# A transformer layer with a mixture of experts: three routing groups over one pool of blocks

### What does this kernel compute?

```python
h = _layernorm(x) * (1 + ca) + sa
x = x + ga * attention(h)                     # Wq, Wk, Wv, Wo with biases
h = _layernorm(x) * (1 + cb) + sb
xf = h.reshape(-1, 128)
logits = xf @ gate_w + gate_b
top_w, top_i = jax.lax.top_k(logits, 2)       # of 8 experts
gw = softmax(top_w)
combine = (gw[:, :, None] * one_hot(top_i, 8)).sum(1)
out = 0
for e in range(8):
    he = gelu(xf @ w1[e] + b1[e])             # 128 -> 512
    out = out + combine[:, e:e + 1] * (he @ w2[e] + b2[e])
shared = gelu(xf @ ws1 + bs1) @ ws2 + bs2
x = x + gb * (out + shared)
```

### Which lines change?

The batches are routed in three groups of 3, 3 and 2. The places of all groups come from one pool of 71 blocks: a group first fills the block that the groups before left begun for an expert, and then takes new ones. `READY` is [16, 40, 71]: so many blocks are full after each group for any split, and a table made on DVE after each group (`table`: expert, place) says which block is computed as the m-th; the load of a block reads its place from that table. `list_blocks` is new. The prefix sums by five doublings become one `tensor_tensor_scan`. The gate `gb` is multiplied into `ws2`, for each batch, on GpSimd (`gate_ws2`), so `add` is one addition. The shared strips' places are new: none between strips, 3 + 4 + 5 in the three `END` stretches, 4 in the first blocks. The logits stay beside the rows (`keep_rows` copies twice, not four times). Eight strips are summed from block 57 on, four by GpSimd and four by DVE, and the other eight at the end.

```diff
-HALVES = 2
-NBH = NB // HALVES
-TH = NBH * C
-BLOCKS = 2 * NBH * S // BT + NX - 1
-ALL = HALVES * BLOCKS
-RING = 6
+GROUPS = (3, 3, 2)
+G = len(GROUPS)
+FIRST = [sum(GROUPS[:g]) for g in range(G + 1)]
+ALL = 2 * NB * S // BT + NX - 1
+full_after = lambda batches: (2 * batches * S - NX * (BT - 1)) // BT
+begun_after = lambda batches: (2 * batches * S + NX * (BT - 1)) // BT
+READY = [full_after(FIRST[g + 1]) for g in range(G - 1)] + [ALL]
 ROW = E + 2
-SPARE = RING * BT
+SPARE = ALL * BT
...
-        AFTER = {3: 11, 10: 12, 17: 13, 24: 14, 31: 15}
-        FIRST_SUM = BLOCKS + 3
-        sum_after = {FIRST_SUM + 4 * u: u for u in range(HS)}
+        LAG, BACK = 3, 4
+        UPS = {}
+        END = {2 * FIRST[1] + BACK - 1: (0, 1, 2), 2 * FIRST[2] + BACK - 1: (3, 4, 5, 6), STRIPS + BACK - 1: (7, 8, 9, 10, 11)}
+        AFTER = {0: 12, 1: 13, 2: 14, 3: 15}
+        EARLY = begun_after(FIRST[G - 1])
+        sum_after = {EARLY + 2 + 3 * (u // 2) + u % 2: u for u in range(8)}
+        by_pool = (0, 2, 4, 6)
+        pool_sums = lambda u: sum(w <= u for w in by_pool)
+        dve_sums = lambda u: u + 1 - pool_sums(u)
         sent_of = lambda j, blocks: (blocks - j + RY - 1) // RY * Q * 16
+        AHEAD, EACH, AHEAD_2 = 48, 3, 14
+        place_of = lambda m, k: table[window_of(m)][m:m + 1, k:k + 1]
...
+                sp.dma_start(ex[b][:, :, :], slots[bass.ds(i, 1)].rearrange("o p q e -> p (o q) e")).then_inc(ex_in[b], 16)
...
                 b = m % RX
-                if m == 0 or m == BLOCKS:
-                    sp.wait_ge(sent[m // BLOCKS], 2 * TH * 16)
...
                     sp.wait_ge(meta_v, m - RX + 1)
-                sp.dma_start(ex[b][:, :, :], slots[m]).then_inc(ex_in[b], 16)
...
                     sp.wait_ge(shared_v, STRIPS)
-                if u % HS == 0:
+                if u in (0, 2 * FIRST[G - 1]):
                     for j in range(RY):
-                        sp.wait_ge(y_sent[j], sent_of(j, (u // HS + 1) * BLOCKS))
+                        sp.wait_ge(y_sent[j], sent_of(j, EARLY if u == 0 else ALL))
                 need(sp, stored[b], 16 * (u // RC))
...
                 if m in sum_after:
                     load_results(sum_after[m])
                 if m - 3 in sum_after:
                     store(sum_after[m - 3])
-            for u in range(HS, HS + RC):
+            left = len(sum_after)
+            for u in range(left, left + RC - 1):
                 load_results(u)
-            for u in range(HS, STRIPS):
+            for u in range(left, STRIPS):
+                if u + RC - 1 < STRIPS:
+                    load_results(u + RC - 1)
                 store(u)
-                if u + RC < STRIPS:
-                    load_results(u + RC)
             for b in range(RC):
...
                         scr["slots"], bass.IndirectOffsetOnAxis(ap=slot[h][:, k, t:t + 1], axis=0),
-                        h2_rows[h][:, t, :], None).then_inc(sent[h], 16)
+                        h2_rows[h][:, t, 0:ROW], None).then_inc(sent[h], 16)
+            def gate_ws2(n):
+                if n >= 6:
+                    pool.wait_ge(down_mm, 2 * (n - 6) + 2)
+                nc.gpsimd.tensor_tensor(ws2_of(n), ws2[:, :, :], rows[:, 1, n:n + 1, :].to_broadcast([P, HC, E]),
+                                        ALU.mult).then_inc(gated_p, 1)
             def results(m):
                 b = m % RY
...
+            for n in range(6):
+                gate_ws2(n)
             pool.wait_ge(slot_v, 1)
-            scatter(0, range(2 * TH))
+            scatter(0, range(2 * TH[0]))
             pool.wait_ge(slot_v, 2)
-            AHEAD, BETWEEN = 6, BLOCKS - 6
-            upto = lambda m: AHEAD + (2 * TH - AHEAD) * min(m, BETWEEN) // BETWEEN
-            scatter(1, range(AHEAD))
+            upto_1 = lambda m: min(2 * TH[1], AHEAD + EACH * m)
+            upto_2 = lambda m: min(2 * TH[2], max(0, AHEAD_2 + (m - READY[0])))
+            scatter(1, range(TH[1]))
+            for n in range(6, NB):
+                gate_ws2(n)
+            scatter(1, range(TH[1], AHEAD))
             for m in range(ALL):
                 results(m)
-                scatter(1, range(upto(m), upto(m + 1)))
-                if m - 2 in sum_after:
+                scatter(1, range(upto_1(m), upto_1(m + 1)))
+                if m + 1 == READY[0]:
+                    scatter(1, range(upto_1(m + 1), 2 * TH[1]))
+                    pool.wait_ge(slot_v, 3)
+                    scatter(2, range(AHEAD_2))
+                if m >= READY[0]:
+                    scatter(2, range(upto_2(m), upto_2(m + 1)))
...
             def shared_downs(u):
-                need(pe, gated_v, u)
+                need(pe, shared_v, u)
+                pe.wait_ge(gated_p, u // 2 + 1)
                 pe.wait_ge(gelu_a, u * HC + HC)
                 for q in range(SC):
                     for j in range(HC):
                         last = nc.tensor.matmul(down[:, q * E:q * E + E], hid[u % 2][:, j, q * P:q * P + P],
-                                                ws2[:, j, :], start=j == 0, stop=j == HC - 1)
+                                                ws2_of(u // 2)[:, j, :], start=j == 0, stop=j == HC - 1)
...
-                    turn_back(s - LAG)
+                if s >= BACK:
+                    turn_back(s - BACK)
                 if s in END:
                     first_u, *others = END[s]
                     shared_ups(first_u)
                     for u in others:
                         shared_ups(u)
+                        if u == first_u + 1:
+                            count_up(group_of(s - BACK))
                         shared_downs(u - 1)
-                        if u == first_u + 1:
-                            count_up((s - LAG) // HS)
                     shared_downs(others[-1])
             pe.wait_ge(x1_v, STRIPS)
             pe.wait_ge(h2_a, STRIPS)
...
             for m in range(ALL):
+                waits = m + 1 in READY and m + 1 < ALL
                 expert_ups(m)
-                if m + 1 < ALL and m + 1 != BLOCKS:
+                if m + 1 < ALL and not waits:
                     turn_ex(m + 1)
-                if m > 0:
+                if m > 0 and m not in READY:
                     expert_downs(m - 1)
-                if m + 1 == BLOCKS:
-                    turn_ex(m + 1)
-                if m - 1 in AFTER:
-                    shared_downs(AFTER[m - 1])
+                    if m - 1 in AFTER:
+                        shared_downs(AFTER[m - 1])
                 if m in AFTER:
                     shared_ups(AFTER[m])
+                if waits:
+                    expert_downs(m)
+                    if m in AFTER:
+                        shared_downs(AFTER[m])
+                    turn_ex(m + 1)
             expert_downs(ALL - 1)
...
             def keep_rows(u):
-                here, t = h2_rows[u // HS], u % HS * SC
+                g = group_of(u)
+                here, t = h2_rows[g], (u - 2 * FIRST[g]) * SC
                 beside = ps[:, 7, 0:(SC - 1) * (E + NX)].rearrange("p (c e) -> p c e", c=SC - 1)
+                if u == 2 * FIRST[G - 1]:
+                    dve.wait_ge(sent[0], 2 * TH[0] * 16)
                 dve.wait_ge(back_mm, u + 1)
-                nc.vector.tensor_copy(logits[:, u * SC:u * SC + SC - 1, :], beside[:, :, E:E + NX])
-                nc.vector.tensor_copy(logits[:, u * SC + SC - 1, :], back[SC - 1][:, E:E + NX])
-                nc.vector.tensor_copy(here[:, t:t + SC - 1, 0:E], beside[:, :, 0:E])
-                nc.vector.tensor_copy(here[:, t + SC - 1, 0:E], back[SC - 1][:, 0:E]).then_inc(rows_v, 1)
+                nc.vector.tensor_copy(here[:, t:t + SC - 1, :], beside)
+                nc.vector.tensor_copy(here[:, t + SC - 1, :], back[SC - 1]).then_inc(rows_v, 1)
             def add(u):
-                n, b = u // 2, u % 2
-                here = x1[:, n, chunks(u), :]
-                need(dve, shared_v, u - 1)
+                here = x1[:, u // 2, chunks(u), :]
                 dve.wait_ge(down_mm, u + 1)
-                tt(part[b], three(down, SC), rows[:, 1, n:n + 1, :].to_broadcast([P, SC, E]), ALU.mult).then_inc(gated_v, 1)
-                dve.wait_ge(gated_v, u + 1)
-                need(dve, xn_a, u + 1)
-                tt(here, here, part[b], ALU.add).then_inc(shared_v, 1)
...
+                until = summed(fresh[:, :])
+                step(tt(new_b[g][:, :], until[:, :], fresh[:, :], ALU.subtract))
+                if g:
+                    step(tt(new_b[g][:, :], new_b[g][:, :], new_end[g - 1][:, NX - 1:NX].to_broadcast([P, NX]), ALU.add))
+                step(tt(new_end[g][:, :], new_b[g][:, :], fresh[:, :], ALU.add))
...
+                    seen, room, jump = small[3], small[4], small[5]
+                    tt(seen[:, :], rows_n[g - 1][:, :], before, ALU.add).then_inc(count_v, 1)
+                    dve.wait_ge(count_v, g + 1)
+                    step(ts(room[:, :], begun[g - 1][:, :], float(BT), None, ALU.mult))
```

(142 more changed lines are left out.)

238 lines of the change are left out of this document (142 added, 96 removed).

### What did one profiled run look like?

One profiled execution on the slowest core, in us unless ns is written; L12 is line 12 of the kernel. 1 busy time (PEld: TensorE's weight loads), 2 busy tenths in 40 slices (PEclk: granted clock), 3 DMA queues, 4 the chain that ended last, 5 costly groups with the idle time before them and its releaser, 6 DMA issues.

```text
span 934.8 us, 16075 instructions
## 1 busy us (share of the span) xinstructions
PE 808.9 (87%) x5241; PEld 713.3 (76%) x5241; DVE 664.9 (71%) x1311; ACT 386.2 (41%) x790; POOL 629.2 (67%) x400
## 2 busy tenths in 40 slices
PE   4898999999999999377798798999999799899940
PEld 3687888888888888376486567999998798899940
DVE  4379998989898989765654464555655567877745
ACT  4413142332414110265647543556555455565510
POOL 1969597979797975500067772777777766878850
PEclk9999999999999999699999989999999889999985
DMA  4880101101010300154031122444444365565636
GB/s 173 242 261 0 46 1 46 41 5 46 0 45 0 113 1 22 44 172 169 1 112 51 52 78 74 130 124 151 152 130 128 95 207 161 157 215 163 220 102 207
DMA packets 73436, 96.70 MB, mean 103 GB/s; under 512 B 26432, under 2 KB 47696, under 8 KB 73232
## 3 DMA queue, kind: packets, MB, share of 16 engines
q1 hardware_dynamic: 64272, 77.00, 26.9%
q0 software_dynamic: 9088, 18.76, 5.7%
HBM read 58.20 MB, written 37.52 MB: 102 GB/s over the span
## 4 chain that ended last, share of the span: by engine, by line
PE 35%; DVE 8%; ACT 5%; issue 4%; DMA 3%; POOL 3%; DVEq 0%; SPq 0%; POOLq 0%; ACTq 0%
PE ps L909 11%; PE ps L877 5%; PE ps L869 4%; PE ps L898 4%; PE ps L900 3%; PE ps L899 3%; ACT feed_space L981 2%; POOL results_scratch L796 2%; PE ps L886 2%; DMA out<-feed_space 1%; DVE w_low L1183 1%; PE ps L858 1%; PE ps L839 1%; DMA feed_space<-results_scratch 1%; ACT L990 1%
## 5 line engine op out<-in xcount | busy, mean ns | idle before, releaser
L221 POOL TENSOR_TENSOR attend_qk_prod<-attend_qkv 128x2048 f32<-128x2048 f32 x64 | 235.5, 3708 | 67.3 <-ACT attend_qkv L295 67.3
L552 PE MATMUL ps<-attend_qk_prod,ident 128*128 128x256 f32 x1024 | 230.4, 383 | 0.0
L552 PEld LDWEIGHTS ps<-attend_qk_prod,ident 128*128 128x128 f32 x1024 | 195.8, 192 | 29.4
L788 POOL DMA_INDIRECT slots_scratch<-feed_h_rows,feed_slot x128 | 127.7, 998 | 120.1 <-DVE feed_slot L1167 81.8
L796 POOL DMA_INDIRECT results_scratch<-feed_space,feed_row x156 | 157.1, 1007 | 72.5 <-issue 39.9
L1011 ACT ACTIVATE feed_space<-ps,b 128x256 f32<-128x256 f32 x312 | 122.8, 475 | 148.3 <-PE ps L900 148.2
L898 PE MATMUL ps<-feed_x_high,w_high 128*128 128x256 f32 x312 | 96.6, 310 | 17.5 <-DVE w_low L1183 12.6
L421 DVE TENSOR_REDUCE attend_sums<-attend_pv_prod_dve 128x128 f32<-128x2048 f32 x48 | 107.7, 2269 | 0.0
L414 DVE TENSOR_TENSOR attend_pv_prod_dve<-ps,attend_qkv 128x2048 f32<-128x2048 f32 x48 | 107.1, 2258 | 0.0
L909 PE MATMUL ps<-feed_w,feed_space 128*128 128x128 f32 x768 | 93.9, 276 | 0.0
L909 PEld LDWEIGHTS ps<-feed_w,feed_space 128*128 128x128 f32 x768 | 90.2, 193 | 0.0
(11 more groups left out here) (162 smaller groups left out, 1372.7 us busy)
## 6 DMA issues: line engine op xcount, KB each, us to landing
feed_w<-in_w_parts SPq DMA_DIRECT2D x48, 256.0 KB
slots_scratch<-attend_blank SPq DMA_DIRECT2D x13, 780.0 KB, 10.9
feed_ex<-slots_scratch SPq DMA_DIRECT2D x78, 130.0 KB
feed_space<-results_scratch SPq DMA_DIRECT2D x32, 256.0 KB, 3.6
mod_rows<-in_w_parts SPq DMA_DIRECT2D x30, 256.0 KB, 2.8
attend_x<-in_x SPq DMA_DIRECT2D x8, 512.0 KB, 4.3
o_scratch<-attend_out SPq DMA_DIRECT2D x8, 512.0 KB, 3.3
merged<-in_x SPq DMA_DIRECT2D x8, 512.0 KB, 3.6
```

Of the source, the lines that this page charges most:

```text
L221: nc.gpsimd.tensor_tensor(qk_prod[c % QK_RING][:, :, :, :], q.unsqueeze(3).to_broadcast([P, D, H, H]), kk.unsqueeze(2).to_broadcast([P, D, ...
L552: last = nc.tensor.matmul(score[g][:, j, :], ident[:, :], flat(qk_prod[c % QK_RING][:, d, :, :]), start=d == 0, stop=d == D - 1)
L788: nc.gpsimd.indirect_dma_start(scr["slots"], bass.IndirectOffsetOnAxis(ap=slot[h][:, k, t:t + 1], axis=0), h2_rows[h][:, t, :], None).then ...
```

### How long did it take before?

| | before |
|---|---|
| median of three executions | 935.18 us (931.39 to 936.86) |
| the profiled execution: time, span | 936.64 us, 934.8 us |
| TensorE (PE) busy, mean granted clock | 808.9 us (87%), 0.954 |
| DVE busy | 664.9 us (71%) |
| GpSimd (POOL) busy | 629.2 us (67%) |
| ScalarE (ACT) busy | 386.2 us (41%) |

### What was predicted before the run?

TensorE alternates waiting on DVE and ScalarE with full stretches, then is full in the expert blocks; the tail is transfers and additions. 24 - 26 - 11 = -13 us, another 3 us off: 935 - 16 = 919 us, between 902 and 936.

### Did it help?

Run time went down by 2.6%.

The changed kernel takes 909.32 us (median of four executions, 908.18 to 910.31) against 935.43 us: the ratio is 0.9735, with a 95% interval of 0.9711 to 0.9759. The profiled execution took 908.63 us with a span of 906.8 us; the mean granted clock of TensorE was 0.962. The two traces split into four stages: up to DVE's first instruction of `feed`, from there to the first matmul of an expert block, to the end of the last block's last matmul, and to the end of the span.

The account below looks back on a forecast made before the run.

Parts of the forecast that it names:

- a term without a stage: The estimated 3 us gained from DVE's halved additions and row copies, assigned to no stage of the kernel.
- Moving four shared strips into the routing stretches costs 19 us, and a twelfth strip ahead of the blocks 8 us: Before the blocks: four strips costing 12 us would pay their full 31 us; the twelfth adds 8 us, saved later.
- One more step of lag adds a strip's 5 us: Among the strips before the blocks: the added step costs one more strip's time, 5 us.
- the cheap place of the shared strips: Between strip steps before the change: four shared strips, 31 us of TensorE work, cost only 12 us.
- Seven blocks fewer give 26 us, and the strip that leaves gives 8: Expert blocks: 78 to 71 at 3.77 us each gives 26 us; the shared strip moved ahead gives 8 us.
- Two changes of group in place of one cost nothing: Expert blocks: one more drain of TensorE, but an old drain goes, so set at zero.
- Four of eight strips can be loaded before the last block ends, 11 us: Tail: 2.1 MB loaded early, at 194 GB/s, saves 11 us.
- Nothing in the attention: Attention stage: the forecast had no change there, 0 us.
- Another 3 us from DVE's halved additions and row copies: DVE, no stage given: an estimated further gain of 3 us.
- The way to slower, routing steps that hold the shared downs and GpSimd that stops the ring: Routing chain delays additions; 14 scatters stop the results' ring at first group change: 25 us more, 944 us; slower 0.14.

### Why was the prediction right in its sum and wrong in its terms?

The main cause of the gain is one more step of lag together with the fewer blocks. In each step among the strips TensorE turns a strip, ScalarE modulates it, and TensorE turns it back into rows and logits; the change does the turning back one step later. With this taken back, and the places that move with it, the changed kernel takes 941.8 us, slower than the kernel before (ratio 1.0067), so all of the 26 us hang on it. It pays for what the change loses among the strips; what then stays over, by the profiled executions, is 19.6 us in the blocks, 4.6 us in the attention and 4 us in the other stages. That the sum of 919 us came near the 909 us is luck: the strips and the attention came out 39 us better than forecast, the blocks, the tail and a term without a stage 27 us worse.

- *Moving four shared strips into the routing stretches costs 19 us, and a twelfth strip ahead of the blocks 8 us.* Right as a sum: with the lag taken back, strips and routing take 203.2 us against 175.6 us before, 27.6 us more. The mechanism is half of it: some 11 us are idle time of TensorE that the shared strips no longer fill. Some 17 us are its matmuls, 7.7 of them the twelfth strip's; the others took longer, at a granted clock of 0.91 in this stage where it was 0.94.
- *One more step of lag adds a strip's 5 us.* This is the step that failed, and the largest error. I took the 5.2 us of a strip as given and counted steps. But TensorE stood in each of those steps: it turned a strip, then had to wait for ScalarE to modulate that same strip before it could turn it back, 10.5 us of waits in 55 us of the trace before. With the turning back a step later, the strip at hand is already modulated, and a strip takes 3.5 us. The step of lag took 30.2 us away (203.2 to 173.0 us): 16 us of idle time, and 14 us by which the same matmuls are shorter, at a granted clock of 0.98 instead of 0.91. In the kernel before, alone, it takes 9.9 us: there half of the steps were full of shared work, the waits at the turning back were 12.8 us and not 23.2, and the granted clock stayed at 0.94. I had read the cheap place of the shared strips (four strips, 31 us, for 12 us) as a virtue of the place, when it was the sign of idle time that could go.
- *Seven blocks fewer give 26 us, and the strip that leaves gives 8.* The size was off: the blocks' stage is 19.6 us shorter. At the free pace of 3.43 us seven blocks are 24.0 us, and a block with a shared strip takes 10.7 us, so the strip is 7.3 us; 31 us went, and 12 us came back as new waits. (Six blocks fewer in the kernel before, alone, gave 20 us.) The new waits are GpSimd's above all: from block 22 to block 39 the changed kernel loses 12.0 us against the free pace. With the third group's scatters spread over the first 16 blocks that is 0.9 us, but the first change of group loses 9 us more, and the kernel takes 902.2 us, 7 us less. It could not be read from GpSimd's busy share, but from a count: two results and one scatter a block are three transfers of 1.27 us, 3.8 us against 3.43.
- *Two changes of group in place of one cost nothing.* Wrong by 3 us: by the first matmuls of the blocks the two lose 3.4 and 10.1 us against the free pace, and the one change of the kernel before, with the blocks ahead of it, 10.5 us. After the second, TensorE's granted clock is 0.54 from 750 to 760 us, for the most part its lower level of 1.2 GHz, and the first matmuls of two blocks take 0.41 us each instead of 0.28 us; after the change in the kernel before those of one block do. Of the 10.1 us, 4.2 us go when the scatters are earlier, so they were a wait for GpSimd. How much of the other 5.9 us is the drain (a group's last block is finished before the next group's first one is turned) and how much the clock is not settled.
- *Four of eight strips can be loaded before the last block ends, 11 us.* The size was off: 1.2 us. The queue issues in order and stood at a store that waited for GpSimd's sum. With three of the loads moved ahead of that store the tail is 2.7 us shorter, no more, because the last loads wait for the last block's results and then for a free buffer of five, each for a store, 4.5 us apart. The bytes divided by the rate were the wrong price; the tail is a chain.
- *Nothing in the attention.* Wrong by 4.6 us: thirteen blanking copies held the queue for 28 us and with it the load of the third batch. The new copies alone in the kernel before bring the end of the attention 5.7 us forward, and 935 us to 930 us, though the interval of that ratio (0.994 to 1.0003) just reaches 1.
- *Another 3 us from DVE's halved additions and row copies.* Not shown: no run isolates it, and with the halved copies but without the lag the strips were not shorter.
- *The way to slower, routing steps that hold the shared downs and GpSimd that stops the ring.* Both halves happened in part, instead of the 25 us. The shared downs waited 9.5 us for DVE's additions where they waited 2.1 us before, and the third group's scatters cost 7 us net.

The sums that moved from GpSimd to DVE are not where the time went: three of them put 3 us each before a block, but the blocks with sums lose 10.7 us against the free pace in all, and 13.3 us before. The rest of `w1` is split there in 0.69 us each time; in the kernel before eight of 35 such splits took 1.75 us, beside GpSimd's sums. The Trainium skill, "GPSIMD Engine Reference", section "Key points", says that GpSimd shares its SBUF interfaces with VectorE and contends with DVE instructions of two SBUF inputs; by that rule this split, which has two, is slowed, and the trace agrees. So is, in the changed kernel, the last addition of a sum, 1.93 us instead of 0.69 three times, and in both kernels a cast of 128x2, which has one input, at some 1.0 us instead of 0.16.

### What carries over to other kernels?

Before counting steps, ask what TensorE waits for inside a step: a result that another engine makes of the step's own product can be had without a wait one step later, and work that seems to fit in for little may only be filling that wait. Compare the granted clock of the stretch as well, since here half of the gain among the strips was matmuls that ran at a higher one. The Trainium skill, "Perfetto Trace Analysis", section "Optimization Strategy", gives the order, to find the gaps on the limiting engine and then the slice that releases each; here the waits of 395 to 450 us named it in one line. For each engine that serves a loop in order, count its instructions per turn against the turn's length, and for a queue that issues transfers in order, look for the wait that stands ahead of the load that matters.

### What did the runs show of the hardware that was not expected?

Thirteen copies of 780 KB from SBUF to DRAM kept the issuing queue for 27.8 us; eight of 1,154 KB from DRAM to DRAM, a little less in all, kept it for 6.0 us, though both streams ran at 318 to 347 GB/s. At the second change of group TensorE stood for 4.3 us, and its 256-column matmuls then took 0.41 us each for two blocks, against 0.28 us; at the first change, after 1.8 us, they stayed at 0.28 us. The length of the stand alone does not tell the two apart: with the third group's scatters earlier, TensorE stood for 1.80 us at the second change, and within that block its matmuls went to 0.41 us.
